# The linear-attention stage with the orders of four engines laid out anew

**Profiler page.** One profiled execution on the slowest core, in us unless ns is written; L12 is line 12 of the kernel. 1 busy time (PEld: TensorE's weight loads), 2 busy tenths in 40 slices (PEclk: granted clock), 3 DMA queues, 4 the chain that ended last, 5 costly groups with the idle time before them and its releaser, 6 DMA issues. The chain is left out here.

```text
span 4353.4 us, 93251 instructions
## 1 busy us (share of the span) xinstructions
PE 3593.9 (83%) x25712; PEld 2468.9 (57%) x25713; DVE 3400.2 (78%) x11666; ACT 3009.4 (69%) x6253; POOL 1423.1 (33%) x1501
## 2 busy tenths in 40 slices
PE   7998458289999999999999757787878777878887
PEld 5776358145555555555555446666665566666655
DVE  6887335468888888888888669898987798998966
ACT  2332335389898989989899657777773477777744
POOL 2322430624443344444344332222221222222212
PEclk9999679599999999999999879999999999999998
DMA  0000212100000000000000000000000000000001
GB/s 30 11 10 7 106 57 57 42 3 3 5 7 0 8 1 7 2 6 2 5 5 0 1 22 0 0 0 0 0 0 11 6 1 0 0 0 0 0 0 39
DMA packets 62056, 49.36 MB, mean 11 GB/s; under 512 B 8749, under 2 KB 54770, under 8 KB 61810
## 3 DMA queue, kind: packets, MB, share of 16 engines
q1 hardware_dynamic: 57842, 39.70, 3.0%
q0 software_dynamic: 4096, 8.40, 0.6%
HBM read 30.24 MB, written 17.83 MB: 11 GB/s over the span
## 5 line engine op out<-in xcount | busy, mean ns | idle before, releaser
L293 PE MATMUL bank<-a_hid,a_w_f 128*128 128x512 f32 x1024 | 481.1, 592 | 0.0
L350 ACT ACTIVATE a_hid<-bank,a_cols 128x512 f32<-128x512 f32 x512 | 349.5, 687 | 101.4 <-PE bank L46 99.8
L880 ACT ACTIVATE l_pb<-l_sm,l_nmx 128x128 f32<-128x128 f32 x1024 | 398.2, 391 | 6.4 <-DVE l_nmx L984 3.3
L401 DVE TENSOR_SCALAR a_xn<-bank,a_mv,a_rstd 128x128 f32<-128x128 f32 x1024 | 349.9, 404 | 59.1 <-POOL a_rstd L482 50.8
L1126 POOL TENSOR_TENSOR l_rs<-l_ss,l_mhalf 128x16 f32<-128x16 f32 x128 | 375.2, 2931 | 10.6
L480 POOL TENSOR_SCALAR a_ve<-a_mv 128x4 f32<-128x4 f32 x256 | 58.4, 228 | 935.9 <-DVE a_mv L75 925.5
L1124 POOL TENSOR_SCALAR l_ss<-l_ss 128x16 f32<-128x16 f32 x128 | 32.2, 252 | 1011.0 <-DVE l_ss L1014 1011.0
L745 PE MATMUL bank<-ident_sb,l_qn 128*128 128x128 f32 x1024 | 180.4, 304 | 181.1 <-DVE l_qn L1002 174.2
L44 PE MATMUL bank<-l_w_qkv_lo,l_hs_hi 128*128 128x512 f32 x384 | 205.3, 535 | 110.5 <-DVE l_hs_lo L999 110.5
L70 DVE BATCH_NORM_STATS2 a_st<-bank 128x6 f32<-128x128 f32 x1024 | 224.2, 282 | 67.7 <-issue 37.5
L482 POOL TENSOR_TENSOR a_rstd<-a_ve,a_mhalf 128x4 f32<-128x4 f32 x256 | 265.4, 1037 | 21.3
(11 more groups left out here) (286 smaller groups left out, 11136.4 us busy)
## 6 DMA issues: line engine op xcount, KB each, us to landing
x_sorted<-nr_zeros SPq DMA_DIRECT2D x8, 576.0 KB, 6.6
ex_xin<-x_sorted SPq DMA_DIRECT2D x72, 64.0 KB, 1.8
y_sorted<-ex_yo SPq DMA_DIRECT2D x72, 64.0 KB, 1.6
l_xt<-in_L_attn_hidden_states SPq DMA_DIRECT2D x64, 64.0 KB, 1.8
a_w_f<-in_L_attn_Wf SPq DMA_DIRECT2D x16, 256.0 KB, 2.7
out_x<-n_xn SPq DMA_DIRECT2D x16, 256.0 KB, 2.3
ex_w<-in_L_ffn_W SPq DMA_DIRECT2D x8, 256.0 KB, 4.3
l_w_qkv<-in_L_ffn_wqkv SPq DMA_DIRECT2D x2, 768.0 KB, 4.3
```

The source lines that it names most:

```text
L293: mm = pe.matmul(bank[:, F, :], w_f2[:, f, :], hid[:, f, :], start=(f == 0), stop=(f == FT - 1))
L350: act.activation(hid[:, f, :], bank[:, H + f % 2, :], ACT.Gelu_apprx_tanh, bias=col_f1(in_block[FF], f)).then_inc(h_done, 1)
L401: last = dve.tensor_scalar(dst[:, c, :], tiles(src)[:, c, :], mv[:, i, c, 0:1], rstd[:, i, c:c + 1], ALU.subtract, ALU.mult)
L880: a = act.activation(pb[:, (c + lag) % 2, h, :], sm[:, h, :], ACT.Exp, bias=nmx[:, h:h + 1], accum_out=psum[:, (c + lag) % 2, h:h + 1])
```

**Timings so far.**

| what | value |
|---|---|
| time, median of 3 runs | 4351.72 us (4350.93 to 4360.17) |
| profiled execution, time / span | 4355.18 us / 4353.4 us |
| TensorE busy over the span | 3593.9 us (83%) |
| VectorE busy | 3400.2 us (78%) |
| ScalarE busy | 3009.4 us (69%) |
| GpSimd busy | 1423.1 us (33%) |
| mean granted TensorE clock | 0.941 of full speed |

**Computes.**

```python
def _layernorm(x, scale, bias):
    m = jnp.mean(x, axis=-1, keepdims=True)
    v = jnp.mean(jnp.square(x - m), axis=-1, keepdims=True)
    return (x - m) * jax.lax.rsqrt(v + EPS_LN) * scale + bias

def _block(x, p):
    residual = x
    q = jnp.einsum('nld,da->nla', x, Wq) + bq
    k = jnp.einsum('nld,da->nla', x, Wk) + bk
    v = jnp.einsum('nld,da->nla', x, Wv) + bv
    Q = jax.nn.elu(q) + 1.0
    K = jax.nn.elu(k) + 1.0
    KV = jnp.einsum('nsh,nsh->nh', K, v)
    Ksum = jnp.sum(K, axis=1)
    Z = 1.0 / (Q * Ksum[:, None, :] + EPS_Z)
    V = Q * KV[:, None, :] * Z
    attn = jax.nn.gelu(jnp.einsum('nla,ad->nld', V, Wo) + bo)
    x = _layernorm(attn + residual, ln1_s, ln1_b)
    residual = x
    h = jax.nn.gelu(jnp.einsum('nld,df->nlf', x, Wf1) + bf1)
    ff = jax.nn.gelu(jnp.einsum('nlf,fd->nld', h, Wf2) + bf2)
    return (_layernorm(ff + residual, ln2_s, ln2_b), None)
```

**Patch.** The orders of TensorE, ScalarE, VectorE and GpSimd inside a turn are written anew. On TensorE the second products of a sequence are spread over two turns (tile 0 at the end of one, tiles 1 to 3 in the next) and alternate with the first products of the sequence behind it; the key and query products come in the first half of the turn and the value product at its end; the transposes stand singly between products. ScalarE starts a turn with the Exp and Ln group, then loads the Gelu table. The lag of Z moves from 2 to 3 and of the coefficients on VectorE from 1 to 2; the transposes and statistics of the second norm move from 7 to 6, and the subtraction that makes `x1_lo` goes from 4 to 5. The one signal for keys and queries (`qk_mm`, `er_done`) becomes two each (`k_mm`, `q_mm`, `ek_done`, `eq_done`). The operations themselves, the buffers and the banks are as before.

The diff, with the removed bodies of the steps left out (they stand above in full):

```diff
--- before.py
+++ after.py
@@ -132,15 +132,15 @@
 
 
 
-    QKV, ACTS, Z, WO, LN1, FF, FF_OUT, LN2 = range(8)
-    BEGIN = LN2 + 1
-    HEAD = LN2
+    LAST = 7
+    BEGIN = LAST + 2
+    HEAD = LAST
 
     rows_in, rows_T, cols_done, cst_done = sem("rows_in"), sem("rows_T"), sem("cols_done"), sem("cst_done")
     wa_in, wo_in, wf_in = sem("wa_in"), sem("wo_in"), sem("wf_in")
     x_done = sem("x_done")
-    qk_mm, v_mm = sem("qk_mm"), sem("v_mm")
-    er_done = sem("er_done")
+    k_mm, q_mm, v_mm = sem("k_mm"), sem("q_mm"), sem("v_mm")
+    ek_done, eq_done = sem("ek_done"), sem("eq_done")
     k_done = sem("k_done")
     e_done = sem("e_done")
     q_done = sem("q_done")
@@ -243,7 +243,7 @@
 
     @block.tensor
     def _(pe):
-        for s in (qk_mm, v_mm, o_mm, t1_mm, t2_mm, u1_mm, u2_mm, f2_mm):
+        for s in (k_mm, q_mm, v_mm, o_mm, t1_mm, t2_mm, u1_mm, u2_mm, f2_mm):
             pe.sem_inc(s, BEGIN)
         pe.sem_inc(h_mm, BEGIN * FT)
         pe.wait_ge(rows_in, 16 * (len(VEC) + 1))
@@ -257,65 +257,74 @@
 
         def step(blk, n):
             at = blk * B + n
...
+            there = [has(blk, n, lag) for lag in range(LAST + 1)]
+
+            def first_product(f):
+                j = at - 5
+                pe.wait_ge(h_done, part_done(j, f - 2))
+                cut = slice(f * P, (f + 1) * P)
+                split_matmul(pe, bank[:, H + f % 2, :], (w_f1_hi[:, cut], w_f1_lo[:, cut]), (x1_hi[:, :], x1_lo[:, :])).then_inc(h_mm, 1)
+
+            def second_product(f, j):
+                pe.wait_ge(h_done, part_done(j, f))
+                return pe.matmul(bank[:, F, :], w_f2[:, f, :], hid[:, f, :], start=(f == 0), stop=(f == FT - 1))
+
+            if there[6]:
+                second_product(1, at - 6)
+            if there[4]:
+                pe.wait_ge(y1_done, done(at - 4))
+                pe.wait_ge(x1_done, done(at - 5))
                 transposes(T1, [y1[:, c * P:(c + 1) * P] for c in range(C)], t1_mm)
...
+            if there[6]:
+                second_product(2, at - 6)
+            if there[5]:
+                if isinstance(n, int) and n == 5:
+                    pe.wait_ge(w_f1_split, blk + 1)
+                pe.wait_ge(x1_split, done(at - 5))
+                first_product(0)
+            if there[6]:
+                second_product(3, at - 6).then_inc(f2_mm, 1)
+            if there[0]:
+                if isinstance(n, int) and n == 0:
+                    pe.wait_ge(wa_in, (blk + 1) * 48)
+                x = xw[:, seq(n, 0), :]
+                pe.wait_ge(x_done, at + 1)
+                pe.wait_ge(ek_done, done(at - 1))
+                pe.matmul(bank[:, KB, :], w_qkv[:, 1, :], x, start=True, stop=True).then_inc(k_mm, 1)
+                pe.wait_ge(eq_done, done(at - 1))
+                pe.matmul(bank[:, QB, :], w_qkv[:, 0, :], x, start=True, stop=True).then_inc(q_mm, 1)
+            if there[5]:
+                first_product(1)
+            if there[7]:
+                pe.wait_ge(xn2_done, done(at - 7))
+                transposes(T2, [xn2[:, c, :] for c in range(C)], u2_mm)
+            if there[3]:
+                if isinstance(n, int) and n == 3:
+                    pe.wait_ge(wo_in, (blk + 1) * 16)
+                pe.wait_ge(v_done, done(at - 3))
+                pe.wait_ge(ff_done, done(at - 6))
+                pe.matmul(bank[:, F, :], w_o[:, :], qv[:, seq(n, 3), :], start=True, stop=True).then_inc(o_mm, 1)
+            if there[5]:
+                first_product(2)
+            if there[4]:
+                pe.wait_ge(xn1_done, done(at - 4))
+                transposes(T1, [xn1[:, c, :] for c in range(C)], u1_mm)
+            if there[5]:
+                first_product(3)
+            if there[6]:
+                pe.wait_ge(y2_done, done(at - 6))
+                pe.wait_ge(x_done, at + (B - 6))
                 transposes(T2, [y2[:, c * P:(c + 1) * P] for c in range(C)], t2_mm)
...
+            if there[5]:
+                if isinstance(n, int) and n == 5:
                     pe.wait_ge(wf_in, (blk + 1) * 16)
...
+                if there[3]:
+                    pe.wait_ge(att_done, done(at - 3))
+                else:
+                    pe.wait_ge(ff_done, done(at - 6))
+                second_product(0, at - 5)
+            if there[0]:
+                pe.wait_ge(kv_done, done(at - 1))
                 pe.matmul(bank[:, VB, :], w_qkv[:, 2, :], x, start=True, stop=True).then_inc(v_mm, 1)
 
         block_loop(pe, step)
@@ -325,64 +334,70 @@
         act.wait_ge(cst_done, 1)
 
         act.sem_inc(x_done, B)
...
+        for s in (ek_done, eq_done, ln_done, z_done, att_done, ff_done):
             act.sem_inc(s, BEGIN)
         act.sem_inc(h_done, BEGIN * FT)
         act.wait_ge(cols_done, 1)
 
         def step(blk, n):
             at = blk * B + n
...
+            there = [has(blk, n, lag) for lag in range(LAST + 1)]
+            exps = there[1] or there[3]
+            if exps:
                 nc.scalar.preload_act_table_set("natural_log_exp_and_others")
...
+            if there[1]:
+                b = block_of(blk, n, 1)
+                act.wait_ge(k_mm, done(at - 1))
+                act.wait_ge(k_done, done(at - 2))
                 apart(act, g)
                 act.activation(ex[:, 1, :], bank[:, KB, :], ACT.Exp, bias=col("bk", b))
...
+                act.activation(re[:, 1, :], bank[:, KB, :], ACT.Relu, bias=col("bk", b)).then_inc(ek_done, 1)
+            if there[3]:
+                k = seq(n, 3)
+                act.wait_ge(v_done, done(at - 4))
+                act.wait_ge(q_done, done(at - 3))
                 apart(act, g)
                 act.activation(zz[:, :], qv[:, k, :], ACT.Ln, bias=eps_z, scale=ksum[:, bass.ds(k, 1)]).then_inc(ln_done, 1)
...
+            if there[1]:
+                act.wait_ge(q_mm, done(at - 1))
+                act.wait_ge(q_done, done(at - 2))
+                apart(act, g)
+                act.activation(re[:, 0, :], bank[:, QB, :], ACT.Relu, bias=col("bq", b))
+                act.activation(ex[:, 0, :], bank[:, QB, :], ACT.Exp, bias=col("bq", b)).then_inc(eq_done, 1)
+            if there[3]:
+                act.wait_ge(ln_done, done(at - 3))
                 apart(act, g)
                 act.activation(zz[:, :], zz[:, :], ACT.Exp, bias=ln_eps_z, scale=-1.0).then_inc(z_done, 1)
...
+            if exps and (not isinstance(blk, int) or blk or n > 2):
+                nc.scalar.preload_act_table_set("gelu_apprx_tanh_and_others")
+
+            def hidden(tiles_of_hidden):
+                b = block_of(blk, n, 5)
+                for f in tiles_of_hidden:
+                    act.wait_ge(h_mm, part_done(at - 5, f))
+                    act.wait_ge(f2_mm, done(at - 6))
+                    apart(act, g)
+                    act.activation(hid[:, f, :], bank[:, H + f % 2, :], ACT.Gelu_apprx_tanh, bias=col_f1(b, f)).then_inc(h_done, 1)
+
+            if there[6]:
+                act.wait_ge(f2_mm, done(at - 6))
+                act.wait_ge(y2_done, done(at - 7))
                 apart(act, g)
...
+                act.activation(ffo[:, :], bank[:, F, :], ACT.Gelu_apprx_tanh, bias=col("bf2", block_of(blk, n, 6))).then_inc(ff_done, 1)
+            if there[5]:
+                hidden(range(2))
+            if there[7]:
+                b = block_of(blk, n, 7)
+                act.wait_ge(u2_mm, done(at - 7))
+                apart(act, g)
+                act.activation(xw[:, seq(n, 7), :], bank[:, T2, :], ACT.Identity, bias=col("ln2_b", b), scale=col("ln2_s", b)).then_inc(x_done, 1)
+            if there[3]:
+                act.wait_ge(o_mm, done(at - 3))
+                act.wait_ge(y1_done, done(at - 4))
+                apart(act, g)
+                act.activation(att[:, :], bank[:, F, :], ACT.Gelu_apprx_tanh, bias=col("bo", block_of(blk, n, 3))).then_inc(att_done, 1)
+            if there[5]:
+                hidden(range(2, FT))
 
         block_loop(act, step)
 
@@ -403,68 +418,71 @@
 
         def step(blk, n):
             at = blk * B + n
...
+            there = [has(blk, n, lag) for lag in range(LAST + 1)]
+            if there[5]:
+                dve.wait_ge(x1_hi_done, done(at - 5))
+                dve.tensor_tensor(x1_lo[:, :], xw[:, seq(n, 5), :], x1_hi[:, :].bitcast(F32), ALU.subtract).then_inc(x1_split, 1)
+            if there[4]:
+                dve.wait_ge(t1_mm, done(at - 4))
+                layer_stats(dve, g, tiles(T1), st[:, 0], mv[:, 0], bn1_done, done(at - 4), mv1_done)
+            if there[7]:
+                dve.wait_ge(rs2_done, done(at - 7))
+                dve.wait_ge(u2_mm, done(at - 8))
+                norm(T2, xn2, 1, xn2_done)
+            if there[3]:
+                old = bass.ds(seq(n, 3), 1)
+                dve.wait_ge(z_done, done(at - 3))
+                dve.wait_ge(va_done, done(at - 3))
+                dve.tensor_scalar(qv[:, seq(n, 3), :], zz[:, :], nva[:, old], va[:, old], ALU.mult, ALU.add).then_inc(v_done, 1)
+            if there[4]:
```

(43 more changed lines are left out.)

**Estimate beforehand.** TensorE was taken to bound the stage, so only its waiting could be won: 55.7 us over 98 turns, 73 us over 128, of which 80%, 58 us, was counted, giving 4294 us, range 4268 to 4335.

**Outcome.** Change in run time: -2.2%.

| what | before | after |
|---|---|---|
| time, median of 4 runs | 4351.33 us (4349.96 to 4360.17) | 4255.91 us (4252.73 to 4260.99) |
| profiled execution, time / span | 4355.18 / 4353.4 us | 4260.99 / 4258.8 us |
| TensorE busy over the span | 3593.9 us | 3573.9 us |
| mean granted TensorE clock | 0.941 | 0.936 |

The ratio is 0.9778, 95% interval 0.9761 to 0.9795: 95.4 us less, where 58 us had been forecast and 4268 to 4335 us was the range. In the two profiled executions the span fell by 94.6 us, nearly all of it in the stage: from the first Gelu of the output product (`a_att`) to the 128th it took 1561.5 us and now takes 1472.1 us.

The account below looks back on a forecast made before the run.

Parts of the forecast that it names:

- TensorE bounds the stage, and only its waiting can be won: In the stage of 128 turns of about 12.2 us, TensorE is busy 95%; no arithmetic is removed, only its waits shrink.
- The waiting is 73 us over 128 turns: TensorE's matmul waits in the stage: 40.6, 7.9 and 7.2 us, together 55.7 us over 98 turns, 0.57 us a turn.
- the 11.6 us of work read off a busy share of 95%: In the stage, TensorE's work alone at full clock would allow turns of about 11.6 us.
- 80% of it is won: Of TensorE's 73 us of waiting in the stage, 58 us is counted; the rest is left to block boundaries and near misses.
- The key product waits only for the key half: On TensorE, the key product needs only the key half of ScalarE's exponentials, some microseconds after it; no separate size given.
- First and second products alternate, so that ScalarE is freed: A hidden tile gets about two products' time to pass ScalarE, which before waited 0.76 us a turn for these products.
- The ring through ScalarE and the shared bank might close at 12.6 us: ScalarE's long round, closed by TensorE's products, might add 0.4 us a turn, ending at 4403 us; chance of slower 0.12.

**Why the time fell by 95 us, and what the prediction got wrong.**

The main cause is that TensorE no longer waits at its key, query and value products. In the kernel before they closed the turn, each right behind a result of ScalarE or VectorE that was only just being made, and everything that those two engines needed next stood behind them: rings of TensorE and one other engine, several of them 12.0 to 12.3 us long, around an amount of TensorE work of 11.4 us. In the changed kernel these products start 1.1 to 2.2 us after the results that they need (in a turn read from its timeline), and TensorE's list of waits no longer has them. What shows that these waits are worth most of the gain is the old kernel with three edits alone, a signal each for keys and queries, the key product first, and the value product of the sequence before put between the first and second products: 4274.3 against 4351.6 us, 77 us, where the whole change won 95. It opens the rings in another way than the change does: key and query products stay at the end of the turn there and are eased by the split signal, which the changed kernel, with its other places and ScalarE's exponentials first, does not need. The split alone took 4321.1 us, the value product moved alone (behind the transposes) 4330.9 us, and both of these together 4325.8 us: whichever ring was opened, the next one closed, with looped turns of 12.02 to 12.13 us.

Point by point:

- *TensorE bounds the stage, and only its waiting can be won: on the last Relu of keys and queries, on the key-value sum and on the normalised tile.* Right. After the change it is idle for 2.6 to 2.8 us of 200 us in most of the stage, and none of these three waits is left in its list.
- *The waiting is 73 us over 128 turns.* This is the term that was mis-sized, and the step that failed. It was the sum of the idle times that the profile shows before TensorE's waiting matmuls, 0.57 us a turn. By the starts of the instructions a looped turn took 12.27 us for work that runs in 11.39 us when nothing is waited for (the turn of the changed kernel with the products in pairs), and an unrolled one some 12.05 us: 0.88 and 0.66 us, weighted nine to seven 0.78 us a turn, 100 us over 128 turns. By place, from 1210 to 2310 us and with the turns in which the loop over the blocks jumps back, the starts give 0.66 us a turn at the key and query products, 0.19 at the value product and 0.10 at the transposes of the normalised tile, where the idle times gave 0.41, 0.07 and 0.08. What the idle times leave out was hidden in records that count as busy: a 128x128 transpose has a record of 0.27 us, but the next starts 0.11 us later, so the first 0.16 us of a wait behind it do not show. The Trainium skill ("Perfetto Trace Analysis", section "Tensor Engine Instruction (MATMUL, LD_WEIGHTS)") states that TensorE's profiled end is estimated from the size of the instruction; this trace agrees, by the 0.27 us against 0.11 us. For the same reason the 11.6 us of work read off a busy share of 95% was 0.2 us too much.
- *80% of it is won.* Between the first and the last turn 89 of those 100 us were won; a looped turn fell from 12.27 us to 11.55 us in the mean. The discount of 20% was, if anything, too large; it was taken from too small a sum, and 80% of 100 us would have been 80 us.
- *The key product waits only for the key half.* It does no harm and no good: with the signals joined again in the new order the kernel took 4257.3 us, as against 4255.9 us.
- *First and second products alternate, so that ScalarE is freed.* Wrong. With the first products side by side again the changed kernel took 4237.2 us, 19 us less. The first product of a turn stands behind the subtraction that makes `x1_lo`, the first operation of VectorE's turn; in pairs it stands one second product, 0.86 us, later, and VectorE's late starts reach it less often. In the changed kernel every second looped turn took 11.70 us and not 11.41 us, and by the starts the whole difference lies at that product: it began about 0.3 us late. In all 28 of these turns VectorE's key sum just before had taken 1.59 to 1.67 us; in the turns of 11.4 us it took at most 1.48 us.
- *The ring through ScalarE and the shared bank might close at 12.6 us.* It did not: ScalarE's busy time is 185 to 190 us of 200 us, with waits for the first products of 0.56 us a turn that cost nothing.

What stays open: the last 18 us, between the three edits in the old order and the whole change. In the profiled executions 10.6 us lie between the first and the 128th Gelu of the output product (1482.7 against 1472.1 us), and the rest where the stage fills and drains. The looped turns are shorter in the changed kernel (11.55 us in the mean against 11.76), the unrolled ones the same (11.38 and 11.41 us), and a block of sixteen is 1.0 us shorter (187.4 against 188.4). With the three edits TensorE still meets VectorE's normalised tile (58.0 us of waiting weight loads from 1200 to 2300 us), a wait that the whole change no longer shows; no run changed the lags, ScalarE's order or VectorE's order alone. Of the 19 us that the changed kernel loses against first products side by side, the 28 turns of 11.70 us make about 8 us; how much of the 19 us is the place behind `x1_lo` and how much the key sum, which GpSimd disturbs less when they stand so (told below), was not separated.

**What to carry to other kernels.**

Where engines with fixed orders pass work around, look for the operation that waits for a result just being made while others wait behind it; move it to where its inputs have been ready for a while. Several rings of nearly the same length mean that one cut shows little: the old order gave 31 us for the split signal, 22 us for the value product moved behind the transposes and 27 us for both, but 77 us for the split with the value product put in mid-turn. And size TensorE's waiting by the starts of its instructions against an unhindered stretch, since idle time before a matmul leaves out what the modelled end of the last one covers.

**What the runs showed of the hardware.**

GpSimd and VectorE held each other up. In the changed kernel GpSimd's addition of `y2` meets VectorE's key sum, which reads two SBUF tiles; from its timeline:

```profile
1706.03 1.27 POOL L511 TENSOR_TENSOR a_y<-a_ffo,xw_all 128x512 f32<-128x512 f32 x1 [1.17 <-ACT a_ffo L386]
1706.18 1.67 DVE L445 SCALAR_TENSOR_TENSOR a_kk<-a_ex,a_re 128x512 f32<-128x512 f32 x1
```

The sum ends 0.55 us after the addition, though alone it takes 0.69 us and it began 0.15 us after the addition. So it went through the stage: wherever the addition led by 0.10 us or more, the sum ended 0.55 us behind it, as if it had waited for its end. The instructions of the tile, from 1200 to 2300 us (shortest, median and longest in ns), in the kernel before, where they do not meet:

```profile
L442 DVE SCALAR_TENSOR_TENSOR a_kk<-a_ex,a_re x89: 683/693/694, 1208.1 to 2294.3; 128x512 f32<-128x512 f32 x89
```

in the changed kernel:

```profile
L445 DVE SCALAR_TENSOR_TENSOR a_kk<-a_ex,a_re x95: 678/1327/1724, 1201.1 to 2299.4; 128x512 f32<-128x512 f32 x95
```

and in the changed kernel with the products in pairs:

```profile
L443 DVE SCALAR_TENSOR_TENSOR a_kk<-a_ex,a_re x96: 675/684/1309, 1199.4 to 2296.0; 128x512 f32<-128x512 f32 x96
```

So the same instruction takes 0.69 or 1.33 us by where two orders happen to meet. GpSimd pays too: where the sum led, or followed within 0.06 us, it kept its 0.68 us, and the addition took up to 1.88 us; in the kernel before it took 1.29 us at most. The Trainium skill ("SBUF — State Buffer", section "Who interferes with whom") states that a VectorE instruction with two SBUF inputs contends with a GpSimd instruction that reads SBUF; these rows agree.

The jump back of the loop over the blocks held engines up. In the changed kernel one such jump, which leads back to the loop over the turns of a block, comes near 1287 us; its waits from 1270 to 1300 us:

```profile
DVE a_x_lo L424 <- issue: 3.2, 1, 3.2
PE bank L44 <- DVE a_x_lo L424: 2.3, 1, 2.3
...
ACT L347 <- issue: 2.0, 1, 2.0
```

VectorE stood still for 3.2 us with nothing to wait for that the profile shows, and the turn took 15.6 us. Six turns of the stage are long in this way, one for each jump back of the loop over the blocks; the loop of the first block and that of the last one, which are reached without such a jump, begin without a stop (turns of 11.4 to 11.5 us). The short jumps of the loop over the turns cost VectorE about 0.4 us each at the same instruction (34.5 us in 52 waits from 1200 to 2300 us, five of them long ones). From 1284 to 1292 us the DMA view counts five packets of the instruction queue, and one in the 40 us from 1300 us. The Trainium skill ("Runtime: NRT & Kernel Launch", section "Instruction fetch mechanics") states that a taken branch to code outside the fetched window forces a fetch; the packets agree with it. In the kernel before the same stop came before the statistics of `y1`; these turns took 14.1 us there, and 13.9 to 15.7 us after the change, so this loss was not won back.
